# GAT layers of a graph network: eight irregularly placed chunks are picked in the scores, and the closing stage multiplies with stationary weights and finishes blocks three groups behind

### What is the reference?

```python
# three GATv2 layers, N = 3125 nodes, E = 53125 edges sorted by dst, H = 8 heads, C = 32 features
def gatv2_layer(x, Wl, bl, Wr, br, att, bias, src, dst, n):
    xl = (x @ Wl + bl).reshape(n, H, C)
    xr = (x @ Wr + br).reshape(n, H, C)
    e = jax.nn.leaky_relu(xl[src] + xr[dst], NEG_SLOPE)
    logits = jnp.einsum('ehc,hc->eh', e, att)
    m = jax.ops.segment_max(logits, dst, num_segments=n)
    p = jnp.exp(logits - jax.lax.stop_gradient(m)[dst])
    denom = jax.ops.segment_sum(p, dst, num_segments=n)
    alpha = p / (denom[dst] + 1e-16)
    out = jax.ops.segment_sum(xl[src] * alpha[:, :, None], dst, num_segments=n)
    return out.mean(axis=1) + bias
...
h1 = gatv2_layer(x, Wl[0], ...)                       # likewise layers 1 and 2
x = batchnorm_train(jax.nn.leaky_relu(h1, 0.01) + x, bn_gamma[0], bn_beta[0])
```

### What was edited?

In the scores, chunks 0, 2, 5, 8, 12, 16, 20 and 24 are picked in place of every fourth one: 32 picks in place of 28, and 18 gathered chunks in place of 19. Nine picks stand before chunk 0 in place of five, in the four banks of `ps_u` twice over, and the products have room for two chunks. The loads of chunk 0's starts and the gather of the border rows are issued earlier. In the close, the weights (32 columns) become the stationary side of the projection, the result is copied and turned back by a matmul with the identity, which also opens the accumulation in place of a zero matmul; the copies are made in halves, the weighing shift and the exponential run one group ahead, a group is finished three groups later than it is weighed, and the batch-norm weights have a semaphore of their own.

```diff
-PERIOD = 4
+PICKED = (0, 2, 5, 8, 12, 16, 20, 24)
...
-    gathered = [c for c in range(C) if c % PERIOD]
-    PICKS = Q * len(range(0, C, PERIOD))
-    LEAD = Q + 1
+    gathered = [c for c in range(C) if c not in PICKED]
+    PICKS = Q * len(PICKED)
+    LEAD = 2 * Q + 1
...
-        prod = sb("prod", [128, Q, FW])
+        prod = sb("prod", [128, 2 * Q, FW])
...
-            for n in range(2, LEAD + 1):
+            for n in range(2, LEAD - 1):
                 load_groups(n)
                 load_places(n)
-            load_groups(LEAD + 1)
             sp.wait_ge(s["rows_scattered"], 16 * BN)
             sp.wait_ge(s["border_stored"], 16)
-            for c in range(DEEP):
+            load(0)
+            load_groups(LEAD - 1)
+            load_places(LEAD - 1)
+            load_groups(LEAD)
+            load_places(LEAD)
+            load_groups(LEAD + 1)
+            for c in range(1, DEEP):
                 load(c)
...
-                    pool.wait_ge(s["wide_stored"], 16)
-                    pool.indirect_dma_start(border[:, :], None, m.wide,
-                                            bass.IndirectOffsetOnAxis(ap=m.range_dst[:, 0:1], axis=0))\
-                        .then_inc(s["border_rows"], 16)
+                            if b == BN - 3:
+                                pool.wait_ge(s["wide_stored"], 16)
+                                pool.indirect_dma_start(border[:, :], None, m.wide,
+                                                        bass.IndirectOffsetOnAxis(ap=m.range_dst[:, 0:1], axis=0))\
...
-                if c % PERIOD == 0:
-                    pe.wait_ge(s["selected"], Q * (c // PERIOD + 1))
+                if c in PICKED:
+                    k = PICKED.index(c)
+                    pe.wait_ge(s["selected"], Q * (k + 1))
                     after(pe, s["src_copied"], c)
                     for q in range(Q):
-                        last = pe.matmul(ps_xs[32 * q:32 * q + 32, :, :], m.stack[:, :], prod[:, q, :], start=True, stop=True)
+                        last = pe.matmul(ps_xs[32 * q:32 * q + 32, :, :], m.stack[:, :], prod[:, Q * (k % 2) + q, :], start=True, stop=True)
...
-                bank = ps_u[n][:, :, :] if n < Q else ps_p[:, :]
+                bank = ps_u[n % Q][:, :, :] if n < 2 * Q else ps_p[:, :]
                 for b in groups:
                     pe.wait_ge(s["mask_made"], n * G1 + b + 1)
-                    if b == 0 and n > Q:
-                        pe.wait_ge(s["selected"], n)
+                    if b == 0 and n >= Q:
+                        pe.wait_ge(s["selected"], n - Q + 1 if n < 2 * Q else n)
...
+                if c == 0 and half == 0:
+                    pe.wait_ge(s["selected"], 2 * Q)
...
-                if i >= Q:
-                    dve.wait_ge(s["src_turned"], PERIOD * (i // Q - 1) + 1)
+                if i >= 2 * Q:
+                    dve.wait_ge(s["src_turned"], PICKED[i // Q - 2] + 1)
                 dve.wait_ge(s["picked"], i + 1)
-                dve.scalar_tensor_tensor(prod[:, q, :], plc[k][:, :], m.place[:, 0:1],
-                                         ps_u[q][:, :, :].rearrange("p g w -> p (g w)") if i < Q else ps_p[:, :],
+                dve.scalar_tensor_tensor(prod[:, i % (2 * Q), :], plc[k][:, :], m.place[:, 0:1],
+                                         ps_u[q][:, :, :].rearrange("p g w -> p (g w)") if i < 2 * Q else ps_p[:, :],
                                          ALU.is_equal, ALU.mult).then_inc(s["selected"], 1)
...
-            for i in range(Q):
+            for i in range(2 * Q):
                 make_masks(i + 1)
                 select(i)
...
-        own_t = [sb(f"own_t{k}", [128, 2 * GB, 128]) for k in range(2)]
+        own_t = [sb(f"own_t{k}", [128, 2, GB, PN]) for k in range(2)]
+        own_f = [sb(f"own_f{k}", [128, PN]) for k in range(2)]
...
-        ps_t = [ps(f"t{k}", [128, 2 * GB, 128]) for k in range(2)]
+        ps_t = [ps(f"t{half}", [128, GB, 128]) for half in range(2)]
+        ps_f = [ps(f"f{k}", [128, 128]) for k in range(2)]
...
-            for to, v in ((gamma, a.bng), (beta, a.bnb)):
-                sp.dma_start(to[:, :], v[layer].partition_broadcast(PN)).then_inc(s["w_loaded"], 16)
             if more:
                 load_weights(sp, a, g, w, s, layer + 1)
+            for to, v in ((gamma, a.bng), (beta, a.bnb)):
+                sp.dma_start(to[:, :], v[layer].partition_broadcast(PN)).then_inc(s["norm_loaded"], 16)
...
+            def raise_(k):
+                act.wait_ge(s["shifted"], k + 1)
+                act.activation(alpha[:, blocks_of(k), :], alpha[:, blocks_of(k), :], ACT.Exp).then_inc(s["own_made"], 1)
+
             def copy_own(k):
-                n = 2 * len(parts[k])
-                act.wait_ge(s["own_turned"], k + 1)
-                after(act, s["own_used"], k - 1)
-                act.activation(own_t[k % 2][:, 0:n, 0:PN], ps_t[k % 2][:, 0:n, 0:PN], ACT.Copy).then_inc(s["own_copied"], 1)
+                held = len(parts[k])
+                after(act, s["own_projected"], k - 1)
+                for half in range(2):
+                    act.wait_ge(s["own_turned"], 2 * k + half + 1)
+                    act.activation(own_t[k % 2][:, half, 0:held, :], ps_t[half][:, 0:held, 0:PN], ACT.Copy).then_inc(s["own_copied"], 1)
+
+            def copy_back(k):
+                rows = len(parts[k]) * D
+                act.wait_ge(s["own_projected"], k + 1)
+                after(act, s["own_back"], k - 1)
+                act.activation(own_f[k % 2][0:rows, :], ps_f[k % 2][0:rows, 0:PN], ACT.Copy).then_inc(s["back_copied"], 1)
 
             if more:
                 load_other_weights(act, a, g, w, s, layer + 1)
+            raise_(0)
             for k in range(K):
-                act.wait_ge(s["shifted"], k + 1)
-                act.activation(alpha[:, blocks_of(k), :], alpha[:, blocks_of(k), :], ACT.Exp).then_inc(s["own_made"], 1)
+                if k + 1 < K:
+                    raise_(k + 1)
+                copy_own(k)
                 if k >= 1:
-                    copy_own(k - 1)
-            copy_own(K - 1)
+                    copy_back(k - 1)
+            copy_back(K - 1)
...
             def turn(k):
                 pe.wait_ge(s["own_weighed"], k + 1)
-                after(pe, s["own_copied"], k - 1)
-                for x in range(len(parts[k])):
-                    for half in range(2):
-                        last = pe.transpose(ps_t[k % 2][:, 2 * x + half, 0:PN],
+                for half in range(2):
+                    after(pe, s["own_copied"], 2 * (k - 1) + half + 1)
+                    for x in range(len(parts[k])):
+                        last = pe.transpose(ps_t[half][:, x, 0:PN],
                                             own[k % 2][:, x, 4 * half:4 * half + 4, :].rearrange("p h f -> p (h f)"), m.ident[0:PN, 0:PN])
-                last.then_inc(s["own_turned"], 1)
-
-            def add(k):
+                    last.then_inc(s["own_turned"], 1)
+
+            def project(k):
+                pe.wait_ge(s["own_copied"], 2 * k + 2)
+                after(pe, s["back_copied"], k - 1)
+                for half in range(2):
+                    for x in range(len(parts[k])):
+                        last = pe.matmul(ps_f[k % 2][32 * x:32 * x + 32, 0:PN], wo[:, half, :], own_t[k % 2][:, half, x, :],
+                                         start=(half == 0), stop=(half == 1))
+                last.then_inc(s["own_projected"], 1)
+
+            def back(k):
                 held = len(parts[k])
+                pe.wait_ge(s["back_copied"], k + 1)
                 after(pe, s["y_ready"], k - 1)
-                pe.matmul(ps_y[k % 2][:, 0:held, :], zero[:, 0:PN], zero[:, 0:held * D], start=True, stop=False)
+                pe.matmul(ps_y[k % 2][:, 0:held, :], own_f[k % 2][0:32 * held, :], m.ident[0:32 * held, 0:32 * held], start=True, stop=False)
                 for x, b in enumerate(parts[k]):
-                    pe.matmul(ps_y[k % 2][:, x, :], m.cross_t[:, b, :], edge[:, :], start=False, stop=False)
-                pe.wait_ge(s["own_copied"], k + 1)
-                for x in range(held):
-                    for half in range(2):
-                        last = pe.matmul(ps_y[k % 2][:, x, :], own_t[k % 2][:, 2 * x + half, 0:PN], wo[:, half, :],
-                                         start=False, stop=(half == 1 and x == held - 1))
-                last.then_inc(s["own_used"], 1)
+                    last = pe.matmul(ps_y[k % 2][:, x, :], m.cross_t[:, b, :], edge[:, :], start=False, stop=(x == held - 1))
+                last.then_inc(s["own_back"], 1)
 
             def sum_up(k):
                 pe.wait_ge(s["y_ready"], k + 1)
@@ -2024,21 +2052,22 @@
                 if k == K - 1:
                     last.then_inc(s["mean_out"], 1)
 
-            pe.wait_ge(s["zero_made"], 1)
             pe.wait_ge(s["edge_loaded"], 16)
-            pe.wait_ge(s["w_loaded"], 16 * 8)
-            for k in range(K):
```

(68 more changed lines are left out.)

### What did one profiled run look like?

The page is one execution under the profiler, slowest core; times in us unless marked ns, Lnnn a source line. Parts: engine busy times, 40 slices in busy tenths (PEclk is TensorE's granted clock), DMA queues, the critical chain, the costliest instruction groups (busy, mean ns, idle before and its releaser), DMA issues. The chain is left out here.

```text
span 5360.1 us, 76348 instructions
## 1 busy us (share of the span) xinstructions
PE 4171.3 (78%) x28496; PEld 2011.4 (38%) x28496; DVE 2873.8 (54%) x5736; ACT 1308.3 (24%) x2338; POOL 3023.7 (56%) x3001
## 2 busy tenths in 40 slices
PE   4597278869678859769868848999959699598795
PEld 3233134423344423344432233333334344344343
DVE  7353445556435556535456527888835355254453
ACT  0022024356324346414336501111100000000000
POOL 7776077722357722347742237766267677476674
PEclk9798589979779979869889958999979799699896
DMA  4242134412124412114322212222123243133331
GB/s 139 58 101 66 18 68 72 71 38 80 36 53 72 72 39 76 54 37 77 67 41 75 63 26 47 46 49 46 28 66 98 58 100 91 46 94 80 83 97 36
DMA packets 686215, 343.48 MB, mean 64 GB/s; under 512 B 517349, under 2 KB 609612, under 8 KB 684316
## 3 DMA queue, kind: packets, MB, share of 16 engines
q1 hardware_dynamic: 592594, 288.74, 21.3%
q0 software_dynamic: 90208, 47.12, 6.9%
q10 hardware_dynamic: 3050, 2.81, 0.2%
HBM read 225.28 MB, written 105.43 MB: 62 GB/s over the span
## 5 line engine op out<-in xcount | busy, mean ns | idle before, releaser
L2743 PE MATMUL tag_hop_ps_p<-tag_hop_mask,tag_pick_table 125*128 125x512 bf16 x4368 | 982.5, 381 | 149.7 <-DVE tag_hop_mask L2682 149.7
L2659 POOL DMA_INDIRECT tag_hop_rows<-node_table,src_ids x832 | 858.6, 1032 | 361.3 <-issue 262.5
L1250 POOL DMA_INDIRECT gat_scores_rows<-node_table,src_ids x912 | 867.9, 952 | 298.0 <-issue 276.7
L2743 PEld LDWEIGHTS tag_hop_ps_p<-tag_hop_mask,tag_pick_table 125*128 125x128 bf16 x4368 | 424.5, 98 | 669.6 <-issue 200.9
L1921 POOL TENSOR_TENSOR gat_messages_weighted<-gat_messages_wide,gat_messages_y 128x512 f32<-128x512 f32 x156 | 198.2, 1271 | 719.8 <-ACT gat_messages_wide L1878 719.8
L2266 POOL DMA_INDIRECT equi_edges_rows<-node_table,src_ids x416 | 409.8, 985 | 181.7 <-issue 123.4
L1267 ACT ACTIVATE gat_scores_bent<-gat_scores_ps_u,gat_bsum 128x512 f32<-128x512 f32 x624 | 378.0, 688 | 424.6 <-PE gat_scores_ps_u L1352 424.6
L1825 DVE TENSOR_TENSOR gat_messages_weighted<-gat_messages_ps_a,gat_messages_y 128x512 f32<-128x512 f32 x468 | 310.4, 684 | 253.4 <-PE gat_messages_ps_a L1764 246.2
L2464 DVE TENSOR_TENSOR equi_edges_prod<-equi_edges_ps_g,equi_edges_hidden 128x1024 f32<-128x1024 f32 x312 | 366.0, 1215 | 113.1 <-PE equi_edges_ps_g L2380 109.5
L2789 ACT ACTIVATE tag_hop_ob<-tag_hop_ps_s 128x512 f32<-128x512 f32 x104 | 62.1, 597 | 1219.6 <-PE tag_hop_ps_s L2768 1219.6
L1339 PE MATMUL gat_scores_ps_p<-gat_scores_mask,gat_scores_table 125*128 125x512 bf16 x1512 | 357.1, 385 | 0.0
(11 more groups left out here) (535 smaller groups left out, 6483.6 us busy)
## 6 DMA issues: line engine op xcount, KB each, us to landing
tag_hop_plc<-place_natural SPq DMA_DIRECT2D x52, 512.0 KB
sums_dram<-tag_hop_ob SPq DMA_DIRECT2D x104, 256.0 KB
tag_hop_grp<-group_natural SPq DMA_DIRECT2D x52, 500.0 KB
gat_sums<-gat_messages_ob SPq DMA_DIRECT2D x78, 320.0 KB
gat_scores_starts<-starts_dram SPq DMA_DIRECT2D x78, 256.0 KB
gat_values<-gat_scores_xs SPq DMA_DIRECT2D x78, 256.0 KB
gat_messages_values<-gat_values SPq DMA_DIRECT2D x78, 256.0 KB
gat_scores_rows<-node_table,src_ids POOLq DMA_INDIRECT x912
```

What stands on the lines that cost most here:

```text
L1250: pool.indirect_dma_start(rows[x % DEEP][:, r, :], None, m.table, bass.IndirectOffsetOnAxis(ap=m.src[:, c * T + r:c * T + r + 1], axis=0))\
L2659: pool.indirect_dma_start(rows[i % 2][:, r, :], None, m.table, bass.IndirectOffsetOnAxis(ap=m.src[:, 2 * i * T + r:2 * i * T + r + 1], axi ...
L2743: last = pe.matmul(ps_p[:, q, :], table[:, v, b * 128:(b + 1) * 128], mask[b][:, q, :], start=(b == 0 and v == 0), stop=(b == G1 - 1 and v ...
```

### How long did it take before?

| | us or share |
|---|---|
| median of 3 runs | 5358.48 (5355.75 to 5362.2) |
| profiled execution, its own time | 5361.84 |
| span of the profiled execution | 5360.1 |
| TensorE busy (matmuls) | 4171.3 (78%) |
| GpSimd busy | 3023.7 (56%) |
| VectorE busy | 2873.8 (54%) |
| ScalarE busy | 1308.3 (24%) |
| mean granted TensorE clock, share of full speed | 0.862 |

### What did the forecast say?

The prediction took GpSimd's serial gathers to bound the scores and a VectorE-TensorE round trip to bound the close. Savings of 60 + 66 = 126 us, about 118 kept, gave 5240 us, range 5218 to 5275.

### Faster or slower?

The kernel now needs 2.4% less time.

The changed kernel takes 5228.99 us (median of 4, 5223.59 to 5234.37) against 5357.11 us (median of 4, 5355.28 to 5362.2): a ratio of 0.9761, 95% interval 0.9749 to 0.9773, 128 us less. The prediction was 5240 us.

What follows compares the result with a forecast made beforehand.

Steps and rivals of the forecast that it cites:

- The scores are bounded by GpSimd issuing gathers one behind the other, 1.25 us each: Scores: GpSimd sets the stage with 304 gathers a layer, about 1.25 us each; 16 fewer gathers save 20 us a layer.
- The 60 us forecast: Scores, three layers: 16 gathers fewer in each, 16 x 1.25 = 20 us a layer, 60 us in all.
- The four extra picks a layer fit in TensorE's idle time ahead of chunk 0: Scores: four more picks of 4.7 us, 19 us a layer, fit before chunk 0, where TensorE idles 26 us.
- the hole of 26 us: Scores, before chunk 0: TensorE idles 26 us for the scattered starts; the added 19 us of picks fit there.
- The irregular places keep GpSimd from being blocked: Scores loop, 23 picks left: irregular places keep GpSimd, three buffers ahead, from being blocked; no separate size given.
- The close is a round trip of 10.76 us a group, and the later finish breaks it: Closing stage: four blocks take 10.76 us passing between VectorE and TensorE; finishing three groups behind breaks the loop.
- Stationary weights of 32 columns cut the projection from 3.6 to about 1 us: Close, TensorE: 3.6 us falls to about 1, a turn back adds 0.5, near 6 us of TensorE a group.
- 22 us a layer, 66 in all, for the close: Close: six groups x 4.8 us = 28 us, less some 6 us for weight building and drain; 66 us in all.
- The slower outcome, in which TensorE becomes the bound of the scores at its lower clock: Scores: 3 us lost on each of 78 chunks, 110 us given back, 5402 us in total; chance of slower 0.02.
- The reserve of 8 us on the sum: Whole kernel: the terms sum to 60 + 66 = 126 us, of which the prediction kept about 118.

### Why was the prediction right?

The main cause of the outcome is two separate stages, each relieved of what bounded it: the scores of the GAT layers, 60.6 us shorter in the trace because GpSimd issues 48 row gathers fewer (their span alone fell by 59.7 us), and their closing stage, 79.0 us shorter because a group of blocks no longer waits for a round trip between the engines. Measured together: 128 us (5357.11 to 5228.99 us). The prediction added up 126 us, kept 118 of them, and gave 5240 us. Both mechanisms were right; that the sum came so near is in part luck, because the close gained 13 us more than its term and parts that the change does not touch took 7 us more.

- *The scores are bounded by GpSimd issuing gathers one behind the other, 1.25 us each.* Right, and shown from both sides. With 288 instead of 304 gathers a layer, the time from the first to the last fell from 413.7 to 393.8 us. With seven chunks picked and all else as changed, it was 413.4 us again and the kernel took 5276.43 us, 47 us more, although TensorE had 12 picks less to do. The 60 us forecast were 60.6 in the stages. Between the kernels with seven and with eight chunks picked it is 54.1 us in these stages and 58.3 us in the span of the gathers. The stages scatter by some 4 us each with TensorE's granted clock behind the last gather (tails of 24.8 to 26.2 us at 0.91 to 0.96, of 28.9 to 29.5 us at 0.76 to 0.81).
- *The four extra picks a layer fit in TensorE's idle time ahead of chunk 0.* Right in effect, wrong in the picture. I took it that they would fit into the 26 us in which TensorE waited for the scattered rows of chunk 0, perhaps with the clock kept up. Only three of them ran before those rows had landed: the ninth pick stood 13.3 us waiting for its group ids, whose load is queued behind the wait for the scattered rows, and chunk 0 began 11 us later in its stage than before. The clock didn't stay up either: it had a mean of 0.63 in that gap and 0.70 in the ninth pick. The gathers were not held up by it, because TensorE had more than that to wait for gathered rows anyway: over the three layers 124.1 us before, 57.3 us after. The step that carries the forecast is this slack, not the hole of 26 us.
- *The irregular places keep GpSimd from being blocked.* GpSimd isn't blocked, but the places deserve no credit: with every fourth chunk picked it had waited 0.3 us for a free buffer, and with the eight chunks at even distances the kernel took 5223.24 us and the gathers of layer 0 spanned 394.1 us. What counts is how many chunks are picked.
- *The close is a round trip of 10.76 us a group, and the later finish breaks it.* Right. With the new multiplication but a finish one group behind, the loop stood at 9.01 us a group and the kernel took 5273.28 us, 44 us more than with both. The order alone, with the multiplication of before, took 5254.38 us, 7.98 us a group. With both, two groups of layer 0 stood 5.10 and 5.61 us apart, and TensorE, with work for 24.00 of 24.00 us there, sets the pace. Starting from the kernel with the new scores alone (5302.65 us), the order takes off 48 us, the stationary weights 29 us, and both together 74 us: nearly the sum. These kernels were not all timed on the same occasion, so a few microseconds of such differences are noise.
- *Stationary weights of 32 columns cut the projection from 3.6 to about 1 us.* Right: 1.06 us, with 0.64 us for the turn back, at a granted clock of 0.50 like the 3.57 us before. Four outputs of 32 partitions stand side by side in one bank. The Trainium skill (TensorEngine Tiling (Array Packing), "When to Use Tiling") names just this swap: where the moving side has 32 columns, swap the sides and tile fourfold over columns. The trace agrees in direction, 3.57 to 1.06 us for the same 16 matmul records; here a copy of 0.28 us and a matmul of 0.64 us that turn the result back come on top.
- *22 us a layer, 66 in all, for the close.* This is the term that was too small: it measured 25.6, 30.8 and 22.6 us, 79.0 in all. In layer 0 the six steps from finish to finish, put at 28 us less in all, went from 60.0 to 25.8 us, 34 less: a group was put at 6 us and took 4.0 to 5.6. The start of the stage, put at 6 us more with the weight building and the drain, took 8.6 us more (first finish 32.1 us into the stage, 23.5 before). In layer 1 TensorE's granted clock rose to 1.00 for some 7 us near the end, and groups took 2.43 us there; no part of the prediction had that. On the other side, some 7 us of the 138.9 were lost in parts that the change does not touch, 5 of them in the TAG hops. In the seven kernels traced, all with the same TAG code, the time from the first to the last gather of these hops ran from 1321.1 to 1330.1 us, and the changed kernel has the longest; no effect of the change is shown in that.
- *The slower outcome, in which TensorE becomes the bound of the scores at its lower clock.* It didn't come: TensorE still waited 57.3 us for gathered rows.

The reserve of 8 us on the sum was not needed.

What is left open:

- Whether the earlier load for chunk 0 and the earlier border gather do anything by themselves. Together with the longer front they are worth at most the 6.5 us that the seven-chunk kernel's scores were under those of before, and most of these 6.5 us go with the clock.
- Which part of the new order in the close earns its share. The shift one group ahead and the finish three groups behind were only put back together.
- The separate semaphore for the batch-norm weights was not tried alone. The first weighing of layer 0 stood 9.0 us into the stage before and 8.9 us after, so no gain of it shows.

### What carries over to other kernels?

A chunk moved from a serial queue of indirect DMAs to an engine with slack was worth nearly the queue's issue time of that chunk here: 58 to 60 us in the gathers' span for 48 gathers of 1.25 us. That held while the other engine still waited for the queue (57.3 us left). Compare the two sums first, and don't expect a gain from the placement alone. Where three engines pass a small tile around and each is idle for most of the round, first move the consumer some groups back, then shorten the matmuls: the two gains here nearly added up, 48 and 29 us. Then look at what feeds the loop: here the first weighings wait for GpSimd's gathers. Count a pick or a load that is queued behind an unrelated wait as starting after that wait.

### What did the runs show of the hardware?

In the later part of the close of layer 0 TensorE was busy without a gap (24.00 of 24.00 us) and still had half its clock (0.50, the 1.2 GHz level); in layer 1 of the changed kernel the grant rose to 1.00 (2.4 GHz) near the end. Busy times of the engines in that stretch of layer 0 and in three stretches of layer 1, with the granted clock:

```profile
core 0: us, PE busy (x) PEld busy (x) DVE busy (x) ACT busy (x) POOL busy (x), PEclk, DMA share, GB/s
1421.00:1445.00 24.00, 24.00 (x150) 20.61 (x150) 9.66 (x33) 5.52 (x15) 1.67 (x2) 0.50 0.02 3
...
2174.00:2206.00 32.00, 10.68 (x69) 8.76 (x70) 14.81 (x54) 4.22 (x12) 24.66 (x24) 0.50 0.21 34
2206.00:2219.00 13.00, 13.00 (x85) 11.50 (x85) 7.28 (x23) 4.52 (x11) 1.52 (x2) 0.54 0.03 5
2219.00:2226.00 7.00, 7.00 (x74) 5.70 (x74) 2.63 (x10) 2.04 (x6) 0.00 (x0) 1.00 0.01 2
```

Two finishes there then stand 2.43 us apart:

```profile
2219.61 0.29 DVE L2109 TENSOR_TENSOR gat_close_y<-gat_close_y,gat_close_ps_y 125x128 f32<-125x128 f32 x1 [2.64 <-PE gat_close_ps_y L2046]
...
2222.04 0.29 DVE L2109 TENSOR_TENSOR gat_close_y<-gat_close_y,gat_close_ps_y 125x128 f32<-125x128 f32 x1 [1.49 <-PE gat_close_ps_y L2046]
```

What TensorE did before: 13.00 of 13.00 us busy in the stretch in which it began to rise, 10.68 of 32.00 in the one ahead. In layer 0 it was as busy and the clock stayed at 0.50; what tells the two apart the runs don't show. Before the change no close had more than 0.50 (the same columns, layers 0 and 2; layer 1 is like layer 0):

```profile
1406.00:1499.00 93.00, 56.45 (x244) 51.56 (x244) 30.14 (x100) 8.88 (x16) 25.63 (x25) 0.50 0.09 13
...
3072.00:3156.00 84.00, 55.86 (x242) 51.07 (x242) 23.25 (x65) 8.89 (x16) 25.65 (x25) 0.50 0.07 9
```

With the eight chunks at even distances it was the close of layer 0 that had a mean of 0.60, and took 60.3 us. So the same close of the same layer took 60.3 us in one kernel and 66.5 us in another, and a forecast of such a stage should carry 6 us as spread.
